# First attention stage: elementwise products read one operand from PSUM, the gate's factor moves behind the product, and ScalarE computes the gate's silu

### Which function is being tuned?

```python
def _L1_attn_ref(tokens, Wqg, Wkv, Wout):      # 16 heads, keys of 16, values of 64
    qg = split_heads(tokens @ Wqg, HEADS)
    kv = split_heads(tokens @ Wkv, HEADS)
    queries, gates = (qg[..., :DIM_KEYS], qg[..., DIM_KEYS:])
    keys, values = (kv[..., :DIM_KEYS], kv[..., DIM_KEYS:])
    queries, keys, values = (l2norm(queries), l2norm(keys), l2norm(values))
    sim = jnp.einsum('bhid,bhjd->bhij', queries, keys)
    attn = jnp.square(jax.nn.relu(sim))
    aggr = jnp.einsum('bhij,bhjd->bhid', attn, values)
    out = tanh_norm(aggr) * jnp.tanh(jax.nn.silu(gates))   # tanh(|aggr|) * aggr / |aggr|
    ...
    return out @ Wout
```

### What was edited?

All elementwise work on the scores and the aggregate takes at least one operand straight from PSUM. The square of a pair's scores multiplies the relu in SBUF by the raw scores in PSUM on DVE (six pairs) or is an in-place ACT square (pairs 2 and 4); a score bank is thus free for PE only after that product for the six pairs. There is no SBUF copy of the aggregate: ACT squares it out of PSUM in two halves and DVE multiplies it out of PSUM by the gate in two halves, taking turns on banks 4 and 5. POOL multiplies its factor into `o` (now two buffers) instead of into the gate, and squares nothing. ACT makes the gate's silu in one pass. On DVE `take_oT(tail, 0)` and the product stand ahead of `norm_of(tail, 1)`, the product for `att` stands ahead of `norm_of(att, 0)` in slot 5, and `combine` moves from slot 5 to slot 4.

```diff
@@ -310,14 +310,12 @@
         qT = two("qT", [P, PAIRS, SEQ], F16)
         kT = two("kT", [P, PAIRS, SEQ], F16)
         v = two("v", [P, 2, HEADS * DV])
-        tanh_g = two("tanh_g", [P, 512])
         silu_g = two("silu_g", [P, HEADS * DV])
         gate = two("gate", [P, 2, HEADS * DV])
         RING = 4
         attn = [sb(f"attn{n}", [P, 2, 512]) for n in range(RING)]
-        aggr = sb("aggr", [P, 2, 512])
         aggr_sq = sb("aggr_sq", [P, 2, 512])
-        o = sb("o", [P, 2, 512])
+        o = two("o", [P, 2, 512])
         oT = sb("oT", [P, 2, PAIRS, P])
         x3 = two("x3", [P, 2, D])
         sem_scope.append(ctx.enter_context(ExitStack()))
...
-        POOL_PAIRS = (2, 3, 6)
+        ACT_PAIRS = (2, 4)
+        DVE_PAIRS = tuple(g for g in range(PAIRS) if g not in ACT_PAIRS)
 
 
         scope.pop().close()
...
@@ -635,16 +628,16 @@
                 chain.need(n)
                 pool.tensor_tensor(o_len[:], o_norm[:], o_inv[:], ALU.mult).then_inc(s["o_len_made"], 1)
 
-            def scale_gate(q, hf):
-
-                hold(s["gate_made"], 2 * q.n)
+            def scale_output(q, hf):
+
                 hold(s["o_tanh_made"], 2 * (q.n - 1) + hf + 1)
                 pool.tensor_tensor(o_factor[:], o_tanh[:], o_inv[:], ALU.mult).then_inc(s["o_factor_made"], 1)
                 hold(s["o_factor_made"], 2 * (q.n - 1) + hf + 1)
+                hold(s["o_product"], 4 * (q.n - 1) + 2 * hf + 2)
                 for j in range(2):
-                    part = gate[q.p][:, j, 512 * hf:512 * hf + 512].rearrange("q (h d) -> q h d", d=DV)
+                    part = o[hf][:, j, :].rearrange("q (h d) -> q h d", d=DV)
                     ins = pool.tensor_tensor(part, part, o_factor[:, HALF * j:HALF * j + HALF].unsqueeze(2).to_broadcast([P, HALF, DV]), ALU.mult)
-                    ins.then_inc(s["gated"], 1)
+                    ins.then_inc(s["o_made"], 1)
 
             def half(fetch, front, att, tail):
                 if fetch:
...
@@ -655,28 +648,20 @@
                         gather_slots(fetch.p)
                 if tail:
                     length_of(tail, 1)
-                if att:
-                    square(att, POOL_PAIRS[0])
-                if tail:
-                    scale_gate(tail, 1)
-                if att:
-                    square(att, POOL_PAIRS[1])
+                    scale_output(tail, 1)
                 if front:
                     hold(s["inv_made"], front.n)
                     hold(s["v_copied"], 4 * front.n)
                     vv = v[front.p][:].rearrange("q j (h d) -> q (j h) d", d=DV)
                     pool.tensor_tensor(vv, vv, inv3[:, 4 * HEADS:].unsqueeze(2).to_broadcast([P, 2 * HEADS, DV]), ALU.mult).then_inc(s["v_made"], 1)
-                if att:
-                    length_of(att, 0)
                 if fetch:
                     hold(s["var3"], fetch.n)
                     n = chain.step(pool.tensor_scalar(veps3[:], meanvar3[:, :, 1], 1.0, LN_EPS, ALU.mult, ALU.add))
                     chain.need(n)
                     pool.tensor_tensor(rstd3[:], veps3[:], minus_half[:, 0:2], ALU.pow).then_inc(s["rstd3"], 1)
                 if att:
-                    scale_gate(att, 0)
-                if att:
-                    square(att, POOL_PAIRS[2])
+                    length_of(att, 0)
+                    scale_output(att, 0)
                 chain.restart()
 
...
+            def square(att, g):
+                act.wait_ge(s["relu_made"], PAIRS * (att.n - 1) + g + 1)
+                r = attn[g % RING]
+                act.activation(r[:], r[:], ACT.Square).then_inc(s["attn_made_act"], 1)
+
             def square_of(front, k, src):
 
                 wait(act, s["sq_reduced"], 6 * (front.n - 1) + k - 1)
                 act.activation(squares[k % 2][:], src, ACT.Square).then_inc(s["qk_squared"] if k < 2 else s["v_squared"], 1)
 
             def gate_tanh(front, j):
-                wait(act, s["o_made"], 2 * (front.n - 2))
+                wait(act, s["o_product"], 4 * (front.n - 2))
                 act.wait_ge(s["silu_made"], 4 * (front.n - 1) + 2 * j + 2)
-                act.activation(gate[front.p][:, j, :], silu_g[j][:], ACT.Tanh, scale=0.5).then_inc(s["gate_made"], 1)
+                act.activation(gate[front.p][:, j, :], silu_g[j][:], ACT.Tanh).then_inc(s["gate_made"], 1)
 
             def take_aggregate(q, hf):
-                wait(act, s["o_made"], 2 * (q.n - 1) + hf)
+                wait(act, s["o_norm_made"], 2 * (q.n - 1) + hf)
                 act.wait_ge(s["attn_read"], PAIRS * (q.n - 1) + 4 * hf + 4)
-                act.activation(aggr[:], psum[:, 4:6, :], ACT.Copy).then_inc(s["aggr_out"], 1)
-                act.wait_ge(s["aggr_out"], 2 * (q.n - 1) + hf + 1)
-                act.activation(aggr_sq[:], aggr[:], ACT.Square).then_inc(s["aggr_sq_made"], 1)
+                act.activation(aggr_sq[:, 0, :], psum[:, 4, :], ACT.Square).then_inc(s["aggr_sq_made"], 1)
+                act.wait_ge(s["o_product"], 4 * (q.n - 1) + 2 * hf + 1)
+                act.activation(aggr_sq[:, 1, :], psum[:, 5, :], ACT.Square).then_inc(s["aggr_sq_made"], 1)
 
             def tanh_of_norm(q, hf):
                 wait(act, s["o_factor_made"], 2 * (q.n - 1) + hf)
...
@@ -874,9 +864,13 @@
                     if front and g in (3, 4):
                         for h in range(2):
                             m = 4 * (front.n - 1) + 2 * (g - 3) + h + 1
+                            wait(act, s["gate_made"], 2 * (front.n - 2) + g - 2)
                             act.wait_ge(s["g_ps"], m)
-                            wait(act, s["silu_made"], m - 2)
-                            act.activation(tanh_g[h][:], ring[G_BANK[g - 3][h]][:], ACT.Tanh, scale=0.5).then_inc(s["g_tanh"], 1)
+                            act.activation(silu_g[g - 3][:, 512 * h:512 * h + 512], ring[G_BANK[g - 3][h]][:], ACT.Silu).then_inc(s["silu_made"], 1)
+                    if att and g in ACT_PAIRS:
+                        square(att, g)
+                    if front and g == 4:
+                        gate_tanh(front, 0)
                     if tail and g == 1:
                         take_oT(tail, 0)
                     if front and g == 5:
@@ -885,8 +879,6 @@
                         act.activation(terms[:, :, :, 0, :].rearrange("q j h d -> q (j h) d"), qk[:].rearrange("q j h d -> q (j h) d"), ACT.Copy).then_inc(s["high_made"], 1)
                     if tail and g == 5:
                         take_oT(tail, 1)
-                    if front and g == 5:
-                        gate_tanh(front, 0)
                     if att and g == 5:
                         take_aggregate(att, 0)
                     if front and g == 5:
...
 
-                wait(pe, s["relu_made"], PAIRS * (att.n - 1) + g - 1)
+                before, n = (g - 2) % PAIRS, att.n - 1 - (g < 2)
+                if before in ACT_PAIRS:
+                    wait(pe, s["relu_made"], PAIRS * n + before + 1)
+                else:
+                    wait(pe, s["attn_made"], len(DVE_PAIRS) * n + DVE_PAIRS.index(before) + 1)
                 if g == 0:
                     pe.wait_ge(s["qkT_act"], 2 * att.n)
                     pe.wait_ge(s["qkT_dve"], 2 * att.n)
@@ -1096,13 +1092,14 @@
             def aggregate(q, g):
                 hf = g // 4
                 if g % 4 == 0:
-                    wait(pe, s["aggr_out"], 2 * (q.n - 1) + hf)
+                    wait(pe, s["aggr_sq_made"], 4 * (q.n - 1) + 2 * hf)
+                    wait(pe, s["o_product"], 4 * (q.n - 1) + 2 * hf)
                 if g == 0:
                     pe.wait_ge(s["v_made"], q.n)
-                if g in POOL_PAIRS:
-                    pe.wait_ge(s["attn_made_pool"], len(POOL_PAIRS) * (q.n - 1) + POOL_PAIRS.index(g) + 1)
+                if g in ACT_PAIRS:
+                    pe.wait_ge(s["attn_made_act"], len(ACT_PAIRS) * (q.n - 1) + ACT_PAIRS.index(g) + 1)
                 else:
-                    pe.wait_ge(s["attn_made"], (PAIRS - len(POOL_PAIRS)) * (q.n - 1) + g - sum(x < g for x in POOL_PAIRS) + 1)
+                    pe.wait_ge(s["attn_made"], len(DVE_PAIRS) * (q.n - 1) + DVE_PAIRS.index(g) + 1)
                 for j in range(2):
                     for h in range(2):
                         head = 2 * g + h
...
@@ -1558,17 +1555,21 @@
             def square(q, g):
                 dve.wait_ge(s["relu_made"], PAIRS * (q.n - 1) + g + 1)
                 r = attn[g % RING]
-                dve.tensor_tensor(r[:], r[:], r[:], ALU.mult).then_inc(s["attn_made"], 1)
+                dve.tensor_tensor(r[:], r[:], psum[:, 2 * (g % 2):2 * (g % 2) + 2, :], ALU.mult).then_inc(s["attn_made"], 1)
 
             def norm_of(q, hf):
                 wait(dve, s["o_len_made"], 2 * (q.n - 1) + hf)
-                dve.wait_ge(s["aggr_sq_made"], 2 * (q.n - 1) + hf + 1)
+                dve.wait_ge(s["aggr_sq_made"], 4 * (q.n - 1) + 2 * hf + 2)
```

(43 more changed lines are left out.)

### What does the profiler show before the change?

One profiled execution on the slowest core, in us unless ns is written; L12 is line 12 of the kernel. 1 busy time (PEld: TensorE's weight loads), 2 busy tenths in 40 slices (PEclk: granted clock), 3 DMA queues, 4 the chain that ended last, 5 costly groups with the idle time before them and its releaser, 6 DMA issues.

```text
span 1889.8 us, 27744 instructions
## 1 busy us (share of the span) xinstructions
PE 1287.7 (68%) x8554; PEld 856.7 (45%) x8555; DVE 1250.8 (66%) x2884; ACT 736.2 (39%) x1205; POOL 932.0 (49%) x996
## 2 busy tenths in 40 slices
PE   3435324377888777777877788378887778774775
PEld 1223122235666666666665667233333333332665
DVE  6788850188787878787888774456666656673443
ACT  1101001154544444454444443155555544542322
POOL 2356576457666666666666644213132313222664
PEclk7555555588888888888888887578879787987889
DMA  4010004400000000000000000300000000000210
GB/s 131 22 27 15 13 13 89 85 7 1 8 8 7 7 6 6 6 6 6 6 6 6 4 4 3 112 7 18 10 17 9 17 8 8 17 11 13 66 56 14
DMA packets 73493, 41.41 MB, mean 22 GB/s; under 512 B 23825, under 2 KB 68729, under 8 KB 73424
## 3 DMA queue, kind: packets, MB, share of 16 engines
q1 hardware_dynamic: 53040, 28.88, 5.5%
q0 software_dynamic: 20384, 11.67, 3.0%
HBM read 31.63 MB, written 23.87 MB: 29 GB/s over the span
## 4 chain that ended last, share of the span: by engine, by line
PE 41%; DVE 29%; issue 11%; POOL 8%; ACT 6%; DMA 2%; POOLq 1%; another core or an unknown queue 1%; DVEq 0%; SPq 0%; ACTq 0%
PE psum L1110 8%; PE psum L1161 5%; PE psum L1216 4%; DVE terms L1736 4%; POOL xe_dram L573 4%; DVE o L1571 4%; POOL o_inv L634 3%; PE psum L1343 2%; PE psum L1356 2%; PE psum L1239 2%; PE psum L1249 2%; PE psum L1138 2%; PE psum L1277 1%; DVE rden L1423 1%; DVE silu_g L1665 1%
## 5 line engine op out<-in xcount | busy, mean ns | idle before, releaser
L1110 PE MATMUL psum<-v,attn 128*128 128x64 f32 x2048 | 286.6, 299 | 25.7 <-ACT aggr L845 17.1
L1110 PEld LDWEIGHTS psum<-v,attn 128*128 128x128 f32 x2048 | 270.7, 212 | 61.3 <-issue 44.4
L1736 DVE TENSOR_REDUCE terms<-psum 128x2 bf16<-128x512 f32 x256 | 165.2, 690 | 47.0 <-PE psum L1239 41.7
L695 POOL TENSOR_SCALAR veps<-meanvar 128x2 f32<-128x2 f32 x32 | 6.1, 191 | 368.4 <-DVE meanvar L1714 367.3
L914 ACT ACTIVATE prob<-psum 128x512 f32<-128x512 f32 x256 | 138.5, 597 | 87.4 <-PE psum L1204 87.3
L609 POOL DMA_INDIRECT yg<-ye_dram,routel x128 | 140.2, 1096 | 62.3 <-issue 36.0
L1216 PE MATMUL psum<-prob,v 128*32 128x256 f32 x1024 | 161.1, 443 | 1.1 <-ACT pvT L919 0.8
L573 POOL DMA_INDIRECT xe_dram<-rows_out,route x128 | 131.9, 1030 | 39.6 <-issue 39.0
L830 ACT ACTIVATE attn<-psum 128x1024 f32<-128x1024 f32 x128 | 129.8, 1014 | 10.0 <-PE psum L1093 8.9
L1119 PE MATMUL psum<-ident,o 128*128 128x128 f32 x256 | 48.7, 352 | 117.8 <-DVE silu_g L1665 91.0
L1239 PE MATMUL psum<-k_highT,q_highT 32*128 32x256 bf16 x512 | 61.8, 328 | 77.0 <-DVE terms L1736 72.6
(11 more groups left out here) (296 smaller groups left out, 3004.8 us busy)
## 6 DMA issues: line engine op xcount, KB each, us to landing
x4n_dram<-x4n SPq DMA_DIRECT2D x16, 256.0 KB, 4.8
w<-in_w POOLq DMA_DIRECT2D x48, 64.0 KB, 2.3
x_in<-in_x SPq DMA_DIRECT2D x8, 256.0 KB, 2.8
xe_dram<-zero_rows SPq DMA_DIRECT2D x8, 256.0 KB, 3.4
x_dram<-x1s SPq DMA_DIRECT2D x8, 256.0 KB, 2.4
xe_dram<-rows_out,route POOLq DMA_INDIRECT x128, 2.1
xe<-xe_dram SPq DMA_DIRECT2D x16, 128.0 KB, 2.3
x1l<-x_dram SPq DMA_DIRECT2D x16, 128.0 KB, 2.3
```

Of the source, the lines that this page charges most:

```text
L1110: mm = pe.matmul(psum[:, 4 + j, (head % HALF) * DV:(head % HALF + 1) * DV], attn[g % RING][:, h, c * SEQ + j * P:c * SEQ + (j + 1) * P], v ...
L1736: dve.tensor_reduce(terms4[:, 0, j, head:head + 2, 6, 0], bank[4 + a2].rearrange("q (b k) -> q b k", b=2), AX, ALU.max, negate=True).then_ ...
```

### What were the times without the change?

| | before |
|---|---|
| median of 3 runs | 1891.63 us (1890.82 to 1893.6) |
| the profiled execution's time; its span | 1892.29 us; 1889.8 us |
| mean granted TensorE clock, whole span | 0.777 of full speed |
| busy over the span: PE, DVE, ACT, POOL | 68%, 66%, 39%, 49% |
| busy from 700 to 800 us (attention stage): PE, DVE, ACT, POOL | 79.93, 80.08, 49.41, 66.83 us |
| granted clock from 700 to 800 us | 0.85 |

### Faster or slower?

New time over old: 1.0089, so slower.

| | before | with the change |
|---|---|---|
| median | 1892.42 us (1888.93 to 1896.42, 10 runs) | 1910.31 us (1903.62 to 1913.45, 8 runs) |
| ratio to before | | 1.0089 (95% interval 1.0074 to 1.0105): slower by 0.9% |
| profiled execution; its span | 1892.29 us; 1889.8 us | 1905.82 us; 1904.2 us |
| busy over the span: PE, DVE, ACT, POOL | 68, 66, 39, 49% | 69, 62, 39, 43% |
| mean granted clock, whole span | 0.777 | 0.779 |

DVE and POOL have less to do (DVE 1250.8 to 1182.5 us, POOL 932.0 to 820.6 us) and the program is longer. The loss lies in the attention stage: from the first to the last of the sixteen additions that make x3 it is 709.8 us before (486.9 to 1196.8) and 727.5 us after (485.8 to 1213.3), 17.7 us more. The first eleven of the fifteen intervals between these additions lose 18.7 us, the last four, in which the sequences run out, gain 1.0.

The account below looks back on a forecast made before the run. The prediction saw no engine full in the attention stage, a step being a ring of waits of about 50 us. PE's aggregate about 2.2 us later, over 16 steps, made 35 us: 1927 us, range 1835 to 1965.

Parts of the forecast that it names:

- The norm waits about 3.1 us longer: Step start on DVE: the last half's norm waits for the transposes, a copy and two half products, about 3.1 us.
- The roots and the scaling of v end some 1 us later: Mid-step: two silu passes and a collision give back about 2 us; roots and POOL's scaling end some 1 us later.
- Combine meets the scaling and pushes the split, the products and the second aggregate to about 2.2 us later: Late in the step: combine collides with POOL's scaling, eight passes remain, and PE's aggregate begins about 2.2 us later.
- Over 16 steps: Attention stage: the delay of about 2.2 us a step, taken over 16 steps, costs 35 us.
- The strongest way to the other side: Combine passes POOL without collision, the 4.64 us product leaves the path: 75 us gained, 1817 us; chance of faster 0.33.
- A change of table set on ScalarE: If Silu and Tanh lie in different sets, two changes a step cost an estimated 5.3 us of ACT, partly hidden.

Follow-up runs that it names:

- the collision taken away alone: The changed kernel with GpSimd's scaling of v cut to one of 64 columns of each head, leaving work out: 1917.58 us, ratio 1.0126.

### Why the prediction had the direction right and the size wrong

Forecast were 1927 us, 35 us more than before; measured were 1910.31 us, 17.9 us more (ratio 1.0089, 1.0074 to 1.0105). The loss is half of the forecast one. At a threshold of 2% it counts as the same, to which the forecast gave a chance of 0.09.

**The main cause** is the order of VectorE's work at the start of a step: the change puts a copy of PE's transposes and two half products ahead of the norm of the old half, which then begins 3.1 us later (0.20 to 3.29 us in the step). PE's first aggregate, which waits for a ScalarE square behind the first of those products, begins 1.8 us later (1.52 to 3.33). The changed kernel with only the products and the norm moved ahead of that copy took 1870.34 us, ratio 0.9881 (0.9864 to 0.9898) instead of 1.0089. The kernel before with only that copy moved ahead of its norm took 1917.43 us, ratio 1.0147 (1.0130 to 1.0164); there PE's first aggregate kept its place. The norm feeds a long chain: GpSimd's power, a tanh on ScalarE, behind which ScalarE's squares of v stand in its queue, the inverse roots, and the work on VectorE up to PE's second aggregate. In the changed kernel the late aggregate adds to this: the last square of v waits another 0.52 us for a copy of v, behind PE's slow projections. How the loss divides between the late norm and the late aggregate is not shown; moving the products took both away.

**"The norm waits about 3.1 us longer"**: right, 3.09 us.

**"The roots and the scaling of v end some 1 us later"**, since two silu passes and one collision should give back about 2 us of the 3.1: this is the step that failed. The scaling ended 1.0 us earlier (20.29 to 19.27 us in the step), so about 4.1 us came back. The two silu passes were worth 1.4 us (681 ns each). Two collisions went away, not one. GpSimd's power of the norm took 3.99 us beside a VectorE square with both operands in SBUF, and 2.94 us beside a square that reads one from PSUM. The first pass of the inverse roots took 1.79 us beside a GpSimd square, and 0.35 us now that GpSimd squares nothing. The Trainium skill, SBUF — State Buffer, section SBUF: two separate sides, calls the pair of ports that VectorE and GpSimd share an exclusive lock: whichever starts first, a GpSimd operation or a VectorE operation with two SBUF inputs against a GpSimd one that reads SBUF, gets it for the whole instruction. Most of the traces agree (two 0.31 us passes of combine took 2.84 us during the 4.40 us scaling, while a square with one operand in PSUM kept its 1.21 us). The power does not: six passes of combine took 1.91 us beside a power of 2.93 us in the kernel before, and the same 1.91 us with no GpSimd work beside them in the changed one.

**"Combine meets the scaling and pushes the split, the products and the second aggregate to about 2.2 us later"**: the collision is as forecast. The forecast's own terms from the end of the scaling to the aggregate (eight passes of 0.35 us, then 0.9, 2.2 and 2.1) add up to 8.0 us, not to the 7 between its 721 and 728; they lead to 729, 3.5 us a step and 56 us in all. Measured were 7.28 us in a step of the trace, because two of the eight passes ran during the collision; that the written 7 was near is luck. The starting point was 2 us too late, so the output projection behind that aggregate began 0.76 us later than before, not 2.2. Yet neither combine moved back alone (1.0123) nor the collision taken away alone (1.0126) won anything: the split then waited for ScalarE, and the inverse roots came about 1 us later. Only with the norm and the first aggregate early does combine's place count: both moved give 43.88 us a step against 48.47 with the products first alone.

**What the forecast left out** is the granted clock. PE waits 1.70 us at the first aggregate, which it did not before, and the clock is 0.68 in the next 5.4 us. The long wait now has only one aggregate between it and the output projection, which with the addition behind it takes 6.40 instead of 5.44 us on average (36.46 less 30.06, and 34.74 less 29.30). The loss of 1.72 us in a middle step is thus 0.76 up to that projection and 0.96 in it. So the direction was in part luck: less than half of a step's loss came by the forecast's path, and a scaling 2.0 us earlier would have left 0.2 us of its 2.2.

**"Over 16 steps"** was too many as well. Sixteen times 1.72 us would be 27.5 us; the sixteen additions span 17.7 us more. The first eleven intervals between them lose 18.7 us, and the last four, in which the sequences run out, gain 1.0.

**The strongest way to the other side**, that the gated product goes from the path with little in its place (4.7 us a step, 1817 us), came near in a better order: with both orders mended the kernel took 1831.77 us, ratio 0.9686 (0.9668 to 0.9703), though at a higher granted clock too (0.92 from 480 to 1080 us, against 0.84 before). So operands in PSUM, scores that wait for VectorE, and squares and silu on ScalarE do not by themselves bring a loss; they are in that kernel too, where PE waits 1.76 us in a step for a VectorE product before a pair's scores.

**A change of table set on ScalarE** was named as a risk, at two a step. The trace shows two more loads than before in the whole program, 1.28 us each, one at the first silu of the stage and one behind the stage, and none in the steps between: the silu takes 595 ns, as the tanh in its place did (597), and the tanh of the gate follows a square without a gap. The Trainium skill, ScalarE: Activation LUTs, section What ACT_TABLE_LOAD costs, gives about 2.66 us for a switch to a different set, of which about 1283 ns are the load. The trace agrees on the load but shows no idle time beside it: the square before it ended at 384.55 us and the silu behind it began at 385.86.

What stays open: why, with the same 1.70 us wait, the clock stayed lower for longer once combine was moved back (0.53 over 7.3 us against 0.68 over 5.4). Open too is why four kernels with different orders (the change, the change with combine back, the change with the scaling cut short, the kernel before with the one swap) all have steps of 51.1 to 51.2 us. Whether the clock holds the step at this length, and so hides part of what an edit is worth, no run shows.

### What carries over to other kernels?

When a change takes work off an engine with a fixed order, read what the new order puts ahead of the one small operation that feeds a long chain: here a swap of two VectorE instructions in the kernel before costs 1.5%. Test two suspected orders singly and together, because a delay that is hidden behind a longer one shows no price until that one has gone. Ask of a collision which operand of which engine brings it, since each engine's change can take away another's wait. In these kernels a wait of PE was paid a second time in the clock of the work behind it, so read where a wait stands as well as how long it is.

### What did the runs show of the hardware?

Two waits of PE close together, of 1.19 and 1.70 us, were followed by a stretch with a granted clock of 0.68 (0.53 and 0.56 in two other kernels with the same waits), with 16 matmuls of an aggregate in 2.53 to 3.35 us instead of 2.00; with the 1.19 us wait alone the clock stayed at 1.00. Collisions of VectorE and GpSimd lengthened other work than the work that was moved: a GpSimd power took 3.99 us beside a VectorE square of two SBUF operands and 2.94 us beside one that reads PSUM, and a VectorE pass over 96 columns took 1.79 us beside a GpSimd square and 0.35 us without it. With the late norm alone, in the kernel that still squares on GpSimd, the two collisions did not go away but hit the neighbours: a maximum of 16 columns took 1.05 instead of 0.25 us, the second root pass 1.82 instead of 0.21. Relu, Square, Copy, Silu and Tanh follow each other on ScalarE in a step with no load of a table set between them; the first silu of the stage had one, of 1.28 us.
